# The FP4 feed-forward stage as a software pipeline, with its weights quantised inside the Mamba stage

**Profiler page.** How to read it: one execution, slowest core, us unless ns; L and a number is a source line. 1 busy time by engine, 2 the same in 40 slices (tenths; PEclk the granted TensorE clock), 3 DMA queues, 4 the chain that set the end, 5 groups by cost and what they waited for, 6 DMA issues and landing times. The chain is left out here.

```text
span 1655.8 us, 38165 instructions
## 1 busy us (share of the span) xinstructions
PE 1327.3 (80%) x15421; PEld 916.2 (55%) x15421; DVE 1174.3 (71%) x2766; ACT 884.5 (53%) x1543; POOL 1056.7 (64%) x1069
## 2 busy tenths in 40 slices
PE   2688878445454279999997589999999999999986
PEld 1465656333233145666663266676666666666664
DVE  2888888678887177888883357777777777777753
ACT  2566656123223026776765255666666666666652
POOL 3888887144445426766744777777777777777750
PEclk9799989776777579999999699999999999999998
DMA  3000000000000011111100200000000000000000
GB/s 109 1 1 1 1 1 1 0 0 0 0 0 1 30 49 41 43 46 46 44 24 2 84 5 6 5 5 5 5 5 6 6 5 5 12 12 11 12 11 24
DMA packets 34647, 27.40 MB, mean 17 GB/s; under 512 B 14961, under 2 KB 32562, under 8 KB 34482
## 3 DMA queue, kind: packets, MB, share of 16 engines
q1 hardware_dynamic: 34482, 25.07, 4.9%
HBM read 8.02 MB, written 2.10 MB: 6 GB/s over the span
## 5 line engine op out<-in xcount | busy, mean ns | idle before, releaser
L2108 POOL TENSOR_TENSOR d_ss<-d_ss,mhalf 128x16 f32<-128x16 f32 x64 | 187.7, 2932 | 5.3
L1357 ACT ACTIVATE c_pt<-banks 128x512 f32<-128x512 f32 x256 | 142.9, 600 | 25.0 <-PE banks L1651 22.8
L2113 POOL TENSOR_TENSOR d_qa<-d_qa,d_qb 128x1024 f32<-128x1024 f32 x64 | 150.6, 2362 | 0.0
L1554 PE MATMUL banks<-c_ks,c_qs 96*128 96x256 bf16 (+3 forms) x512 | 123.5, 313 | 28.6 <-DMA c_qs<-c_part 18.5
L2300 PE MATMUL banks<-d_wq,d_ht 128*128 128x512 f32 x256 | 128.0, 625 | 16.7 <-DVE d_qb L1989 9.9
L431 POOL TENSOR_TENSOR a_yh<-a_yh,a_tp 128x511 f32<-128x511 f32 (+2 forms) x96 | 116.6, 1221 | 21.4 <-ACT a_tp L483 16.3
L1491 POOL TENSOR_SCALAR_AFFINE_SELECT c_pt<-c_pt 128x384 f32<-128x384 f32 x128 | 67.2, 525 | 98.4 <-ACT c_pt L1357 98.4
L2119 POOL TENSOR_TENSOR d_qn<-d_qa,d_ss 128x1024 f32<-128x1024 f32 x64 | 121.8, 1903 | 2.3
L2185 ACT ACTIVATE d_sq<-banks 128x1024 f32<-128x1024 f32 x64 | 65.6, 1025 | 102.4 <-PE banks L2300 102.4
L2000 DVE TENSOR_REDUCE d_ss<-d_sq 128x16 f32<-128x1024 f32 x64 | 77.6, 1214 | 47.2 <-ACT d_sq L2185 47.2
L1651 PE MATMUL banks<-c_qs,c_ks 128*128 128x384 bf16 (+3 forms) x512 | 100.8, 301 | 4.7 <-ACT c_pt L1357 1.7
(11 more groups left out here) (294 smaller groups left out, 4256.6 us busy)
## 6 DMA issues: line engine op xcount, KB each, us to landing
c_qs<-c_part SPq DMA_DIRECT2D x96, 64.0 KB
c_ks<-c_part SPq DMA_DIRECT2D x192, 32.0 KB
out<-x SPq DMA_DIRECT2D x8, 256.0 KB, 2.6
d_hs<-y SPq DMA_DIRECT2D x64, 31.8 KB
d_w<-in_d_w SPq DMA_DIRECT2D x2, 857.0 KB, 10.2
d_wq<-in_d_wq SPq DMA_DIRECT2D x2, 832.0 KB, 6.2
c_qs<-c_mhl SPq DMA_DIRECT2D x64, 4.0 KB
d_hs<-y SPq DMA_DIRECT2D x48, 0.2 KB
```

The costliest lines, as they stand in the source:

```text
L1357: last = a.activation(PT[:, slot, block_at:block_at + 512], banks[:, at, :], ACT.Exp)
L1554: pe.matmul(to, q[:, t * P:(t + 1) * P], key[:, 2 * pair + j, 0:(t + 1) * P], start=True, stop=False)
L2108: p.tensor_tensor(SS[:, 2, t, :], SS[:, 1, t, :], g["mhalf"][:, 0:2 * H2], ALU.pow)\
L2113: p.tensor_tensor(QA[:, t % 2, :], QA[:, t % 2, :], QB[:, t % 2, :], ALU.add)\
```

**Old kernel.**

| what | value |
|---|---|
| time, median of 3 runs (lowest to highest) | 1655.5 us (1652.66 to 1659.8) |
| profiled execution, time and span | 1657.47 us, span 1655.8 us |
| busy, whole span | PE 1327.3, DVE 1174.3, ACT 884.5, POOL 1056.7 us |
| FP4 stage: first weight step (DVE L759) | starts at 314.24 us |
| FP4 stage: first steps on x (DVE L95) | start at 323.43 us |
| FP4 stage: residual of each sequence (DVE L843), x8 | first at 365.7, then 391.0, 415.6, 439.8, last at 528.9 us |
| attention stage: first POOL instruction | starts at 530.52 us |

**Task.**

```python
def fp4_quant_dequant(x):                       # BLOCK = 16, along the last dim
    xb = x.reshape(shape[:-1] + (shape[-1] // BLOCK, BLOCK))
    scale = jnp.maximum(jnp.max(jnp.abs(xb), axis=-1, keepdims=True) / 6.0, jnp.float32(1e-12))
    xn = xb / scale
    idx = jnp.searchsorted(_MID, jnp.abs(xn))   # nearest of 0, .5, 1, 1.5, 2, 3, 4, 6
    return (_GRID[idx] * jnp.sign(xn) * scale).reshape(shape)

def fp4_linear(x, w):
    return jnp.einsum('bsk,nk->bsn', fp4_quant_dequant(x), fp4_quant_dequant(w))

gate = fp4_linear(x, w_gate)                    # 128 -> 352
y = fp4_linear(x, w_up)                         # 128 -> 352
h = jax.nn.silu(gate) * y
return fp4_linear(h, w_down)                    # 352 -> 128

x = x + _L0_attn_ref(x, ...)                    # Mamba, has its own norm
x = x + _L0_ffn_ref(_layernorm(x), w_gate, w_up, w_down)
```

**Modification.** The FP4 stage becomes a pipeline of the same kind as the Mamba stage: 8 sequences and 2 rounds more, unrolled, with a fixed order for each engine, a PSUM bank for each step, and one semaphore for each step and tile. Of a sequence, the norm, the quantisation of x and the gate matmuls lie in one round, silu, the maxima and the division in the next, and most of the rounding, the transposes, the down projection and the residual in the third. Some work also changes its form and its engine:

- the norm's subtraction and scaling: from four 128x128 instructions of DVE to two 128x512 ones of POOL for a sequence
- the rounding of h: one DVE sum of two tiles (`summed`) and one POOL subtraction (`rounded`) for a tile, where DVE had two steps; ACT writes the constant that both need with one more instruction (`step`). For x the two steps stay on DVE, and ACT has its instruction more
- the ten weight steps: five at the head of round 8 and five at the head of round 9 of DVE's Mamba program, by `fp4_weights`, in buffers that are allocated in the Mamba stage.

```diff
@@ -125,11 +125,13 @@
         return (i + 1) * self.per
 
 
-def pipeline(order, steps, count):
-
-
-
-    for n in range(count + max(lag for lag, *step in order)):
+def pipeline(order, steps, count, first=0, ahead=None):
+
+
+
+    for n in range(first, count + max(lag for lag, *step in order)):
+        if ahead:
+            ahead(n)
...
@@ -207,6 +209,8 @@
     SS = sb("a_ss", [P, TL])
     RS = sb("a_rs", [P, 2, TL])
 
+    WA = sb("b_wa", [P, 2, 6 * P + FF0])
+    WS = sb("b_ws", [P, 4, (6 * P + FF0) // BLK])
...
@@ -387,7 +391,8 @@
 
             pipeline(A_VECTOR_ORDER, dict(stats=stats, normalise=normalise, residual=residual, silu=silu,
                                           raw_step=raw_step, gate=gate, soften=soften, softened=softened,
-                                          weights=weights, decayed=decayed, gather=gather, carry=carry, add=add), B)
+                                          weights=weights, decayed=decayed, gather=gather, carry=carry, add=add), B,
+                     ahead=lambda n: fp4_weights(v, n, w["b_w"][:], WA, WS, g["later"], g["fp4_weights"]))
 
         @block.gpsimd
...
 
-B_AHEAD = ("stats", "normalise", "quotient", "x_exponent", "x_round", "turn_in", "first_gate")
-B_ORDER = [("stats",), ("gate", 2), ("normalise",), ("quotient",), ("gate", 3), ("x_exponent",), ("exponent", 0),
-           ("exponent", 1), ("x_round",), ("exponent", 2), ("exponent", 3), ("round", 0), ("round", 1),
-           ("turn_in",), ("turn_h", 0), ("round", 2), ("round", 3), ("first_gate", 0), ("turn_h", 1),
-           ("first_gate", 1), ("down", 0), ("turn_h", 2), ("down", 1), ("turn_h", 3), ("down", 2), ("down", 3),
-           ("add",)]
-
-
-def b_turns(eng, steps):
-    take(B_ORDER, B_AHEAD, steps, None, (0,))
-    with eng.Fori(0, B - 1) as i:
-        take(B_ORDER, B_AHEAD, steps, (i,), (i + 1,))
-    take(B_ORDER, B_AHEAD, steps, (B - 1,), None)
+B_TENSOR_ORDER = [(1, "gate", 0), (2, "turn_h", 3), (2, "turn_h", 2), (2, "turn_h", 1), (2, "turn_h", 0),
+                  (2, "down"), (0, "turn_in"), (0, "gate", 2), (0, "gate", 3), (0, "gate", 1)]
+B_VECTOR_ORDER = [(0, "stats"), (2, "summed", 3), (2, "exponent", 0), (2, "summed", 2), (1, "silu", 2),
+                  (1, "silu", 3), (1, "hidden", 2), (1, "hidden", 3), (1, "maxima", 2), (1, "silu", 1),
+                  (0, "x_maxima"), (1, "hidden", 1), (0, "x_reciprocal"), (1, "maxima", 3), (1, "maxima", 1),
+                  (1, "silu", 0), (2, "summed", 0), (0, "x_exponent"), (1, "hidden", 0), (1, "reciprocal", 1),
+                  (1, "reciprocal", 2), (1, "reciprocal", 3), (0, "x_rounded"), (1, "exponent", 1),
+                  (1, "maxima", 0), (1, "exponent", 3), (1, "exponent", 2), (1, "reciprocal", 0), (1, "summed", 1),
+                  (2, "add")]
+B_SCALAR_ORDER = [(2, "step", 0), (1, "gate", 1), (1, "gate", 0), (0, "x_step"), (2, "turn_h", 3),
+                  (2, "turn_h", 1), (2, "turn_h", 2), (2, "turn_h", 0), (1, "step", 1), (0, "turn_in"),
+                  (1, "step", 3), (1, "step", 2), (0, "gate", 2), (0, "gate", 3)]
+B_POOL_ORDER = [(0, "deviation"), (0, "normalise"), (2, "rounded", 3), (2, "rounded", 2), (2, "scaled", 2),
+                (0, "x_scales"), (0, "x_quotient"), (2, "scaled", 3), (2, "rounded", 0), (1, "scales", 2),
+                (2, "scaled", 0), (1, "quotient", 1), (1, "quotient", 2), (1, "quotient", 3), (1, "scales", 3),
+                (0, "x_scaled"), (1, "quotient", 0), (1, "rounded", 1), (1, "scales", 1), (1, "scales", 0),
+                (1, "scaled", 1)]
+B_BANK = {("gate", 0): 2, ("turn_h", 3): 3, ("turn_h", 2): 4, ("turn_h", 1): 0, ("turn_h", 0): 7, ("down",): 6,
+        ("turn_in",): 1, ("gate", 2): 4, ("gate", 3): 2, ("gate", 1): 6}
 
 
 def blocks(ap):
-    return ap.rearrange("p (b k) -> p b k", k=BLK)
+    return ap.rearrange("p (n b) -> p n b", b=BLK)
+
+
+def fp4_weights(v, n, raw, wa, ws, loaded, wq):
+
+    wn, wm = wa[:, 0, :], wa[:, 1, :]
+    if n == B:
+        v.wait_ge(*loaded)
+        v.tensor_reduce(ws[:, 0, :], blocks(raw), AX.X, ALU.max, apply_absolute_value=True).then_inc(wq, 1)
+        v.wait_ge(wq, 1)
+        v.tensor_scalar(ws[:, 1, :], ws[:, 0, :], SIXTH_UP, TINY, ALU.mult, ALU.max).then_inc(wq, 1)
+        v.tensor_scalar(ws[:, 2, :], ws[:, 0, :], SIXTH, TINY, ALU.mult, ALU.max).then_inc(wq, 1)
+        v.wait_ge(wq, 3)
+        v.reciprocal(ws[:, 3, :], ws[:, 1, :]).then_inc(wq, 1)
+        v.wait_ge(wq, 4)
+        v.tensor_tensor(blocks(wn), blocks(raw), bc(ws[:, 3, :], BLK), ALU.mult).then_inc(wq, 1)
+    elif n == B + 1:
+        v.wait_ge(wq, 5)
+        v.tensor_scalar(wm.bitcast(U32), wn.bitcast(U32), EXPONENT, None, ALU.bitwise_and).then_inc(wq, 1)
+        v.wait_ge(wq, 6)
+        v.tensor_scalar(wm, wm, 1.0, MAGIC, ALU.max, ALU.mult).then_inc(wq, 1)
+        v.wait_ge(wq, 7)
+        v.tensor_tensor(wn, wn, wm, ALU.add).then_inc(wq, 1)
+        v.wait_ge(wq, 8)
+        v.tensor_tensor(wn, wn, wm, ALU.subtract).then_inc(wq, 1)
+        v.wait_ge(wq, 9)
+        v.tensor_tensor(blocks(raw), blocks(wn), bc(ws[:, 2, :], BLK), ALU.mult).then_inc(wq, 1)
...
-            def rounded(i, t):
-                v.wait_ge(h_r.sem, h_r.at(i, t))
-                v.scalar_tensor_tensor(HW[:, t, 3, :], HW[:, t, 2, :], MAGIC, HW[:, t, 0, :], ALU.add,
-                                       ALU.add).then_inc(h_round.sem, 1)
-                v.wait_ge(h_round.sem, h_round.at(i, 2 * t))
-                v.scalar_tensor_tensor(HW[:, t, 3, :], HW[:, t, 2, :], MAGIC, HW[:, t, 3, :], ALU.add,
-                                       ALU.subtract, reverse1=True).then_inc(h_round.sem, 1)
...
+            def summed(i, t):
+                if t == 0:
+                    if i >= B - 3:
+                        v.wait_ge(h_big[0].sem, h_big[0].at(i))
+                elif t == 1:
+                    v.wait_ge(h_big[1].sem, h_big[1].at(i))
+                elif t == 2:
+                    v.wait_ge(h_big[2].sem, h_big[2].at(i))
+                elif t == 3:
+                    v.wait_ge(h_big[3].sem, h_big[3].at(i))
+                v.tensor_tensor(HW[:, t, 4, :], HW[:, t, 3, :], HW[:, t, 0, :], ALU.add).then_inc(h_sum[t].sem, 1)
...
+            def normalise(i):
+                p.wait_ge(rr_ready.sem, rr_ready.at(i))
+                p.tensor_tensor(V[:], sequence(i), bc(AG[:, :, 0], D), ALU.subtract).then_inc(centred.sem, 1)
+                p.wait_ge(centred.sem, centred.at(i))
+                p.wait_ge(rr_ready.sem, rr_ready.at(i))
+                p.tensor_tensor(V[:], V[:], bc(RR[:, 1, :], D), ALU.mult).then_inc(v_ready.sem, 1)
...
+            def rounded(i, t):
+                p.wait_ge(h_sum[t].sem, h_sum[t].at(i))
+                p.tensor_tensor(HW[:, t, 4, :], HW[:, t, 4, :], HW[:, t, 3, :], ALU.subtract).then_inc(h_round[t].sem, 1)
...
+            def step(i, t):
+                a.wait_ge(h_e[t].sem, h_e[t].at(i))
+                a.activation(HW[:, t, 2, :], HW[:, t, 1, :], ACT.Relu, bias=g["magic"][:, 0:1], scale=MAGIC)\
+                    .then_inc(h_r[t].sem, 1)
+                a.wait_ge(h_r[t].sem, h_r[t].at(i))
+                a.activation(HW[:, t, 3, :], HW[:, t, 2, :], ACT.Identity, bias=BIG[:, 0:1]).then_inc(h_big[t].sem, 1)
...
             def gate(i, t):
-                pe.wait_ge(xt_ready.sem, xt_ready.at(i))
-                if t >= 2:
-                    pe.wait_ge(h_ready.sem, h_ready.at(i, t - 2))
-                else:
-                    pe.wait_ge(h_ready.sem, h_ready.prior(i, t + 2))
+                if t == 0:
+                    pe.wait_ge(h_ready[3].sem, h_ready[3].at(i))
+                elif t == 1:
+                    if i >= 2:
+                        pe.wait_ge(x_out.sem, x_out.at(i - 2))
+                elif t == 2:
+                    pe.wait_ge(xt_ready.sem, xt_ready.at(i))
                 for half in range(2):
-                    last = pe.matmul(banks[:, 2 * (t % 2) + half, 0:FF0], XT[:, t * P:(t + 1) * P],
+                    last = pe.matmul(banks[:, B_BANK["gate", t] + half, 0:FF0], XT[:, t * P:(t + 1) * P],
                                      WGU[:, half * FF0:(half + 1) * FF0])
...
         first, later, filled = sem("loaded_first"), sem("loaded_later"), sem("filled")
+        g["fp4_weights"] = sem("fp4_weights")
         stay = ("ones2", "d_wq", "d_w")
         now = ["consts"] + [n for n in dram if n.startswith("a_")]
         rest = ["masks"] + [n for n in dram if n not in ("x", "masks") + stay and n not in now]
+
+        g["later"] = later, 16 * (len(rest) - 1)
 
```

More of the change, by code:

```diff
@@ L726, in fp4_ffn_phase @@
+    XS = sb("b_xs", [P, 4, L // BLK])
+    XW = sb("b_xw", [P, 7, L])
     XT = sb("b_xt", [P, L])
@@ L732, in fp4_ffn_phase, with sequence @@
     HS = sb("b_hs", [P, TL, 4, FF0 // BLK])
-    HW = sb("b_hw", [P, TL, 5, FF0])
+    HW = sb("b_hw", [P, TL, 6, FF0])
     HT = sb("b_ht", [P, TL, 3 * P])
-    held = sem("b_held")
-    wq = sem("b_weight_steps")
+    wq, filled = g["fp4_weights"], sem("b_filled")
```

(115 more changed lines are left out.)

126 lines of the change are left out of this document (57 added, 69 removed).

**Outcome.** Run time went down by 0.92%.

| | before | after |
|---|---|---|
| median, first comparison (5 runs each) | 1655.5 us | 1643.6 us, ratio 0.9908, 95% interval 0.9887 to 0.9929 |
| median, second comparison (13 and 4 runs) | 1658.41 us | 1640.56 us, ratio 0.9888, interval 0.9869 to 0.9907 |
| profiled execution, time and span | 1657.47 us, span 1655.8 us | 1638.69 us, span 1637.0 us |
| last two rounds of Mamba (between GpSimd's power steps) | 26.6 + 22.5 us | 32.7 + 29.8 us |
| FP4: weights ahead of the first norm | 9.2 us (314.24 to 323.43) | none |

The change makes the kernel 0.9 to 1.1% faster, 12 to 18 us, where 34 had been forecast. GpSimd's "power step" is its one operation for each sequence that raises a variance to a power; as it stands once in each round of Mamba, it serves as a mark in time.

What follows compares the result with a forecast made beforehand. VectorE was taken to pace the FP4 stage, busy 22.14 of a 25 us round. From 1655.5 us, 40 less in FP4 and 6 more in Mamba gave 1621.5; predicted 1622 us, between 1607 and 1638.

Steps and rivals of the forecast that it cites:

- 40 from the FP4 stage: FP4 stage: 176 us in all, without the 9.2 us of weight steps, instead of 216 us.
- the blocks lengthen Mamba by some 6 us: Last two Mamba rounds: the two blocks of weight steps, 9.2 us in all, add some 6 us.
- a round takes 20 us, as VectorE and GpSimd are filled to 0.89: Full FP4 round: two engines near 17.5 us, filled to 0.89, give some 19.7 us, taken as 20 for their overlap.
- a ring as the way to the other side: FP4 stage: fixed orders wait on each other, rounds stay 25 us, time about 1668 us; slower given 0.02.
- filling takes 13 and 18 us, draining 16 and 9: FP4 pipeline's ends: filling rounds 0 and 1 take 13 and 18 us, the draining ones 16 and 9.
- the moved work makes the round shorter: FP4 round: VectorE gives up h's second rounding step (4 x 0.87 us) and the norm (4 x 0.45 at most).
- GpSimd has 17.4 and VectorE about 17 us of work in a round: FP4 round: GpSimd rises from 11.6 to 17.4 us with the moved operations; VectorE keeps about 17 us.

**Why the prediction was wrong.**

The forecast was a gain of 34 us: 40 from the FP4 stage, less 6 in the Mamba stage. The kernel gained 11.9 us in one comparison and 17.9 in another. The direction was right, but both terms were mis-sized. In the traces the FP4 stage gave 27.1 us, 17.9 by the new loop and 9.2 by the absence of the weight steps, and Mamba's last two rounds took 13.5 back.

The main cause of what was measured: moving the weight quantisation into Mamba gains nothing as it was placed, so that only the new loop's gain is left, 17.9 us in the traces (206.2 to 188.3 us from the first norm to the last residual). The ten steps stand as two blocks of five ahead of VectorE's work in Mamba's last two rounds, and these rounds grew from 49.0 to 62.5 us, more than the 9.6 us that the FP4 stage saves. With the steps back in the FP4 stage the kernel took 1640.9 us, against 1640.56 with the change. With the steps in Mamba still, but put singly or in twos and threes where VectorE waited anyway, nine of the ten in the last round, the two rounds took 49.9 us and the kernel 1633.44 us, 26.2 below before. The other part of the missing gain, some 12 us, is the FP4 stage's own length.

- **Step: "the blocks lengthen Mamba by some 6 us." Wrong size, 11.2 to 13.5 measured.** I saw that the second block comes just ahead of a VectorE operation with only 1.03 us of idle time, and still priced both blocks below the 9.2 us that their steps take alone. Three things make it more. First, both blocks delay the whole chain behind them: after the power step of the round before, the first delayed operation comes at 11.3 us instead of 5.4 in the last round, and at 10.1 instead of 5.5 in the round ahead of it. Second, steps are longer beside GpSimd's work: the product with the reciprocals took 2.25 us there and 1.32 alone. Third, TensorE stood idle for 5.46 us behind the second block, and eight matmuls then took 1.81 us instead of 1.00; over the two rounds it had a granted clock of 0.90 and 0.89 where it had 1.00, and needed 47.15 us for matmuls that took 40.74. How the 13.5 us divide between the three isn't shown. Full clock is 2.4 GHz; the 5.3 us behind the idle time had a granted clock of 0.50, which is 1.2 GHz. The Trainium skill, "TensorE: Matmul & The Clock Gate", Part 1, says that the slow clock is the default and that activity of the array releases the fast one; the trace agrees, with 0.50 from 298.86 to 304.20 us, behind the idle time, and 0.96 from there to 315.62 us, in the kernel after.

- **Step: "a round takes 20 us, as VectorE and GpSimd are filled to 0.89." The number nearly held (20.5), the reason didn't.** Both engines were busy for 18.4 of 20.5 us, 0.89 indeed. But with 3.9 us of GpSimd's work left out a round still took 20.4 us. There a ring of waits set it: residual add, VectorE's work up to the up product that frees a PSUM bank, transposes into that bank, copies, down projection, residual add. With the first of those transposes in another bank, and the subtraction still left out, the round took 18.8 us. In the changed kernel the transposes wait for the same bank, but it wasn't run with the other one. The forecast had named a ring as the way to the other side, but only at the price of a full 25 us; its 1668 us for that case doesn't follow either, as six rounds of 25 us with its own filling and draining make 206 us and a time near 1652.

- **Step: "filling takes 13 and 18 us, draining 16 and 9." Too short by about 9 us, the largest miss in the FP4 stage.** The first residual ends 54.5 us after the first norm, where 13 + 18 + 20 = 51 were forecast. The last two residuals come 17.6 and 13.6 us apart, where 16 and 9 were. The work of the last round is short (VectorE busy for 3.8 us of 13.6), but it is one chain through all four engines, and TensorE's granted clock in it is 0.62. With six rounds at 20.5 instead of 20, the whole stage takes 188.3 us where 176 were forecast. This term was put at a guess, with no row behind it.

- **Step: "the moved work makes the round shorter." Right, but it is less than half.** With norm and subtraction back on VectorE a round took 22.2 us, between the 24.4 of the loop and the 20.5 of the changed kernel, and the kernel 1647.25 us in the median of ten executions between 1639.89 and 1657.65. The rest comes from the unrolled three-round order and its own forms.

- **Step: "GpSimd has 17.4 and VectorE about 17 us of work in a round." Both came out at 18.4.** I used durations of the kernel before, where GpSimd was idle half of the time. With both engines busy their operations stretch each other: VectorE's sum of two tiles took 0.69 us on average and 0.46 at least, GpSimd's division 1.05 instead of 0.80. The Trainium skill, "SBUF — State Buffer", section "SBUF: two separate sides", says that a VectorE operation with two SBUF inputs and one of GpSimd that reads SBUF exclude each other on a shared port, and the later one waits for the whole of the other. The trace agrees: the sum that began at 403.39 us took 1.23 us; GpSimd's operation beside it ended at 404.24 and the sum at 404.62.

- **Differences that the change doesn't make were left out.** One kernel, the one before, took from 1650.57 to 1663.37 us in its executions. And the same instructions of Mamba reach their sixth power step between 253 and 263 us in ten traces of seven kernels, 6.6 us earlier in the profiled execution after the change than in the one before. Whether the execution or the kernel decides that isn't shown: three traces of the kernel before differ there by 2.6 us, two of the changed one by 0.2. It is a third of the gain between the two profiled executions, and no single trace shows it.

**What to carry to other kernels.**

Work that is moved into "idle" time must be put where the engine waits, instruction by instruction: each engine's program here is one fixed order, so a block of five steps (6.4 us) delays all that stands behind it, and the stalled TensorE pays a second time with its clock (0.50 behind 5.46 us of idle time). A stage with a busy share of 0.89 on two engines may still be bound by a ring of waits: leave out an operation of the fullest engine, and if the round stays, look for the buffer or bank that the ring goes through. In a pipeline of few rounds count filling and draining as chains of latencies at the low clock, not as shares of a full round.

**What the hardware showed that was not expected.**

Taking four operations of GpSimd out of each round cut VectorE's busy time by 1.2 us as well. Of the exponent mask, an operation of VectorE with one input, this is the view by line in the kernel after (duration in ns: least, median, most):

```profile
L857 DVE TENSOR_SCALAR b_hw<-b_hw x32: 329/340/1162, 348.8 to 494.8; 128x352 uint32<-128x352 uint32 x32
```
```profile
L813 DVE TENSOR_SCALAR b_xw<-b_xw x8: 427/1004/1006, 327.3 to 466.1; 128x512 uint32<-128x512 uint32 x8
```

So this too is stretched beside GpSimd, up to 3.5 times its shortest (1162 against 329 ns), and where the order sets the two side by side (L813) it is so in most rounds. One L813, with GpSimd idle, took 0.43 us; the one at 404.54 us took 1.00 and ended at 405.54, 0.28 us behind the operation that GpSimd had under way from 404.20. That looks like waiting for GpSimd's operation to end; no run tried the two apart. A round of Mamba with the same instructions took 32.0 to 35.0 us, in one trace or another; all three traces of before have 33.6 to 35.0, and both of the changed kernel have three rounds of 32.0 to 32.7. What decides it was not found.
